# Second attention of a two-layer kernel: VectorE's and ScalarE's written-out steps put into loops of two batches

## What was changed

A function `looped` takes the place of `staged` for the four pipelines of the second attention on VectorE and ScalarE. It writes out the first steps (two, four or six of them, by the deepest lag) and the last ones, and runs the rest in a `Fori` loop whose body is two steps of the pipeline. Inside it the batch number is a register expression, so each semaphore count and each tile index that depends on the batch is one too. TensorE's, GpSimd's and SyncE's programs stay as they are. The lags of ScalarE's second pipeline are counted from 0 in place of 2, which leaves its order as it was.

```diff
+def looped(eng, stages):
+
+    deep = max(lag for _, lag in stages)
+    first = deep + deep % 2
+    for i in range(first):
+        for stage, lag in stages:
+            if i >= lag:
+                stage(i - lag, (i - lag) % 2, 0)
+    with eng.Fori(first // 2, NB // 2) as it:
+        for v in range(2):
+            for stage, lag in stages:
+                stage(it * 2 + (v - lag), (v - lag) % 2, 0)
+    for i in range(NB, NB + deep):
+        for stage, lag in stages:
+            if i - lag < NB:
+                stage(i - lag, (i - lag) % 2, 0)
...
-            staged([(copy_gram, 1)])
+            looped(act, [(copy_gram, 1)])
...
-            staged([(exponents, 2), (copy_product, 3), (scale_product, 4)])
+            looped(act, [(exponents, 0), (copy_product, 1), (scale_product, 2)])
...
-                    last = V.tensor_scalar(x2[u][:, j, :], xn1[:, t, 0:D], rrms[:, t:t + 1], None, ALU.mult)
+                    last = V.tensor_scalar(x2[u][:, j, :], one(xn1, t)[:, 0:D], some(rrms, t, 1), None, ALU.mult)
...
-                if b >= 2:
+                if not isinstance(b, int) or b >= 2:
                     scale_rows(b, u, "x2", "C")
 
-            staged([(next_rows, 0), (products, 2), (keep_norms, 3)])
+            looped(dve, [(next_rows, 0), (products, 2), (keep_norms, 3)])
...
-                    last = V.tensor_scalar(s_sb[:, t, :], bank[7 * u][:, j * D:(j + 1) * D], rrms[:, t:t + 1], None, ALU.mult)
+                    last = V.tensor_scalar(one(s_sb, t), bank[7 * u][:, j * D:(j + 1) * D], some(rrms, t, 1), None, ALU.mult)
...
-            staged([(scale_by_keys, 0), (scale_by_queries, 1), (normalise_weights, 2), (keep_result1, 5)])
+            looped(dve, [(scale_by_keys, 0), (scale_by_queries, 1), (normalise_weights, 2), (keep_result1, 5)])
```

## The computation

```python
def _L1_attn_ref(x, norm_weight, w_qkv, temperature, w_out):   # x: (16, 256, 128), 8 heads of 16
    ms = jnp.mean(x * x, axis=-1, keepdims=True)
    xn = x * jax.lax.rsqrt(ms + EPS) * norm_weight
    qkv = jnp.einsum('bnc,oc->bno', xn, w_qkv)
    qkv = qkv.reshape(b, n, 3, HEADS, DHEAD).transpose(2, 0, 3, 4, 1)
    q, k, v = (qkv[0], qkv[1], qkv[2])
    q = _l2norm(q) * jnp.exp(temperature)
    k = _l2norm(k)
    sim = jnp.einsum('bhin,bhjn->bhij', q, k)
    attn = jax.nn.softmax(sim, axis=-1)
    out = jnp.einsum('bhij,bhjn->bhin', attn, v)
    out = out.transpose(0, 3, 1, 2).reshape(b, n, HEADS * DHEAD)
    return jnp.einsum('bnc,oc->bno', out, w_out)
...
    xn = _layernorm(x, axis=-1)
    s = _L1_attn_ref(xn, ...)
    g = _silu(_L1_ffn_ref(xn, ...))      # four experts, the best two of each token
    x = x + s * g
```

## Where the time went without the edit

| what | value |
|---|---|
| time, median of three runs | 850.36 us |
| the profiled execution: own time, span | 847.78 us, 845.7 us |
| instructions | 16894 |
| TensorE (PE) busy | 711.0 us, 84% |
| VectorE (DVE) busy | 567.0 us, 67% |
| ScalarE (ACT) busy | 486.9 us, 58% |
| GpSimd (POOL) busy | 453.8 us, 54% |

### Profiler output for the unedited kernel

The page is one execution under the profiler, slowest core; times in us unless marked ns, Lnnn a source line. Parts: engine busy times, 40 slices in busy tenths (PEclk is TensorE's granted clock), DMA queues, the critical chain, the costliest instruction groups (busy, mean ns, idle before and its releaser), DMA issues. The chain is left out here.

```text
span 845.7 us, 16894 instructions
## 1 busy us (share of the span) xinstructions
PE 711.0 (84%) x5338; PEld 484.1 (57%) x5338; DVE 567.0 (67%) x1292; ACT 486.9 (58%) x919; POOL 453.8 (54%) x398
## 2 busy tenths in 40 slices
PE   0876698779999899978799999989997788999980
PEld 0651122223333233326699988879887777998870
DVE  7777989889899888953243447747736785553454
ACT  0662565458888788884355554767781155555550
POOL 7910444349999899993345444430004775554461
PEclk9997888779999999998899999999997979999995
DMA  8996550112323223224787796652000142777946
GB/s 245 321 286 194 164 164 23 49 46 84 95 84 91 76 85 94 72 90 145 220 238 219 233 280 214 208 162 76 1 1 23 55 174 61 225 227 224 293 137 189
DMA packets 112256, 124.08 MB, mean 147 GB/s; under 512 B 10560, under 2 KB 93168, under 8 KB 112208
## 3 DMA queue, kind: packets, MB, share of 16 engines
q1 hardware_dynamic: 104080, 106.71, 42.5%
q0 software_dynamic: 8128, 16.78, 5.6%
HBM read 82.50 MB, written 40.81 MB: 146 GB/s over the span
## 5 line engine op out<-in xcount | busy, mean ns | idle before, releaser
L685 POOL DMA_INDIRECT yg_dram<-work x138 | 136.8, 991 | 156.7 <-DVE work L1748 133.2
L1258 ACT ACTIVATE work<-wide,work 128x256 f32<-128x256 f32 x324 | 131.8, 473 | 112.5 <-PE wide L897 111.3
L1641 DVE TENSOR_REDUCE work<-wide 128x4 bf16<-128x1024 f32 x128 | 156.8, 1227 | 30.5 <-PE wide L776 29.9
L908 PE MATMUL wide<-work 128*128 128x128 f32 x1296 | 159.8, 278 | 0.0
L908 PEld LDWEIGHTS wide<-work 128*128 128x128 f32 x1296 | 154.1, 195 | 0.6
L897 PE MATMUL wide<-xT,work 128*128 128x256 f32 x552 | 133.2, 385 | 7.8 <-issue 6.2
L649 POOL TENSOR_TENSOR work<-work,biasT 128x1024 f32<-128x1024 f32 x32 | 75.8, 2369 | 70.8 <-ACT work L1196 70.1
L897 PEld LDWEIGHTS wide<-xT,work 128*128 128x128 f32 x552 | 100.7, 193 | 21.1 <-issue 8.8
L1203 ACT ACTIVATE yy<-yy 128x1024 f32<-128x1024 f32 x64 | 67.5, 1055 | 42.3 <-DVE yy L1650 37.6
L649 POOL TENSOR_TENSOR yy<-yy,biasT 128x1024 f32<-128x1024 f32 x32 | 76.0, 2375 | 29.4 <-ACT yy L1196 28.8
L770 PE MATMUL wide<-biasA,turnb 128*128 128x512 bf16 x256 | 85.0, 417 | 3.9 <-ACT bufC L1131 2.9
(11 more groups left out here) (288 smaller groups left out, 1181.0 us busy)
## 6 DMA issues: line engine op xcount, KB each, us to landing
work<-in_wcat SPq DMA_DIRECT2D x73, 578.0 KB, 4.0
work<-stk_dram SPq DMA_DIRECT2D x128, 96.0 KB, 2.7
xg_dram<-empty SPq DMA_DIRECT2D x35, 260.0 KB, 2.7
work<-xg_dram SPq DMA_DIRECT2D x69, 130.0 KB
stk_dram<-yy SPq DMA_DIRECT2D x16, 384.0 KB, 3.0
stk_dram<-yy SPq DMA_DIRECT2D x16, 256.0 KB, 3.1
yy<-yg_dram SPq DMA_DIRECT2D x8, 512.0 KB, 6.7
biasT<-ext_dram SPq DMA_DIRECT2D x1, 3072.0 KB, 15.0
```

The source lines that it names most:

```text
L685: g.indirect_dma_start(out=yg_dram[l], out_offset=bass.IndirectOffsetOnAxis(ap=yid[v][:, s_:s_ + 1].bitcast(u32), axis=0), in_=yb[u][:, s_ ...
L908: last = mm(YP[u][:, s_ * D:(s_ + 1) * D], hb[u][:, c, s_ * P:(s_ + 1) * P], wb[v][:, HID + c * D:HID + (c + 1) * D], start=(c == 0), stop ...
L1258: A(hb[u][:, c, :], bank[2 + 2 * u + c // 2][:, (c % 2) * TS:(c % 2 + 1) * TS], ACT.Gelu, bias=wb[v][:, bc:bc + 1]).then_inc(m["gelu"], 1)
L1641: V.tensor_reduce(nmax[:, :, 2 * place(t):2 * place(t) + 2].rearrange("p c e -> p e c"), wide[t % 2][:, :].rearrange("p (e c k) -> p e c k ...
```

## Timing with the edit

Change in run time: +0.24%.

| | before | after |
|---|---|---|
| time, median | 850.12 us (42 runs, 845.19 to 852.27) | 851.62 us (42 runs, 849.07 to 855.57) |
| ratio, 95% interval | | 1.0024 (1.0014 to 1.0033) |
| the profiled execution: own time, span | 847.78 us, 845.7 us | 851.25 us, 849.2 us |
| VectorE busy | 567.0 us | 569.8 us |
| instructions in the profile | 16894 | 17113 |

The kernel became slower, by 1.2 to 2.8 us (0.0014 and 0.0033 of 850.12) (the ratio is not exactly the quotient of the two medians). Single executions of either kernel scatter over some 7 us, so one pair of profiles can't be subtracted as a whole: the two spans differ by 3.5 us, of which 2.42 lie ahead of the second attention (its first pass starts at 645.52 us before and 647.94 us after), in code that is the same. What can be compared is the distance between steps inside a stage.

A forecast was written before the change was run, and what follows sets the result against it. VectorE was taken to limit the second pass, TensorE being busy throughout the first and the limit behind the second. Terms of 4.5 us (second pass) and 1.3 us (first), together 5.8 us, led to 856.0 us, between 850.0 and 865.0.

The forecast's parts named there:

- VectorE bounds the second pass: Second attention's second pass: VectorE is the limit, busy 16.22 of 18.00 us, a new batch each 1.75 us.
- a delay there reaches the end: After the second pass: TensorE begins the experts only after the last result, so the 5.8 us stays in the end.
- the term for the second pass: VectorE's second pass: register waits and operands add 0.4 us for each of eleven looped batches, 4.5 us.
- a bound of 0.17 us: Loop of the first experts: each register wait or operand costs under 0.17 us; fifteen would take 2.55 us a batch.
- the row behind the bound: First experts' loop: copy at 418.48 and step at 418.82, one register wait and one operand between, 0.34 us apart.
- The overlap: VectorE's second pass: at the bound, fifteen waits and operands exceed the batch by 0.8 us; half, 0.4 us, was counted.
- The term for the first pass: VectorE's first pass: ten waits and operands add 0.15 us for nine batches, 1.3 us; early halved-clock batches hide it.
- The way to a faster kernel: Whole kernel: register work overlaps execution entirely and smaller code spares an unseen fetch, for 848.5 us; chance of faster 0.13.

## Looking back

### Why the prediction had the direction right and the size wrong

The forecast was 856.0 us, 5.6 us above the 850.36 us known then; measured were 851.62 us against 850.12, a loss of 1.2 to 2.8 us. (The forecast's terms add up to 5.8 us, and eleven times 0.4 is 4.4, not 4.5; neither matters here.)

The main cause of the measured outcome is VectorE's second loop. Ten batches take 19.52 us in it and 17.53 when only this pass is written out again: 2.0 us. With that loop alone the kernel took 851.64 us against 848.97 before (ratio 1.0029, 1.0011 to 1.0046); with everything else in loops and this pass written out it took 849.7 us (ratio 1.0001, 0.998 to 1.0021). VectorE is the limit of that stage, and TensorE starts the experts only behind it, so the loss stays.

Point by point:

- That VectorE bounds the second pass, and that a delay there reaches the end, was right.
- The step that failed is the term for the second pass, 4.5 us. It let the fifteen register waits and operands of a batch, which are work of VectorE's sequencer (the part that waits, sets registers and branches), run behind the batch's steps, priced each at a bound of 0.17 us, so that they would take 2.55 us where the batch takes 1.75, and added half of the 0.8 us left over, 0.4 us, for each of eleven batches. Measured are 0.20 us for each of ten looped batches, 2.0 us. The price was wrong: it was counted by source expressions, but the built program has 16 register and branch instructions for two batches, not thirty and a branch, since most waits carry no instruction of their own and one register serves several places. They take 1.04 us a turn, so 0.52 us a batch, a fifth of the 2.55. Nor did the row behind the bound hold a price: its two steps, 0.34 us apart inside a loop, are 0.34 us apart where they are written out too (709.37 to 709.71 before the change).
- The overlap was wrong as well. The forecast compared sums over a whole batch: by that rule and the measured work nothing would have shown, since 0.52 us is far below 1.75. So that the kernel became slower, as forecast, is in part luck. What shows is local: 0.47 us of most turns, at the few steps where the sequencer's work comes late although it would fit into the batch.
- The largest piece of it needs branch and register operands together. With the operands made constant, the branch and the register waits kept, a turn took 3.49 us, the price of the written-out form. With the operands in registers, the sequencer sets those of the second result step only once the first executes, then turns the loop and sets those of the keys' step, and comes late: 0.77 us from result to keys in place of 0.53. A further 0.12 us at the body's first result is register work with no branch near. Some 0.1 us lies in small pieces. With a body of four batches the batches in its middle took 1.78 us against 1.75, all their register work included.
- The term for the first pass, 1.3 us, was too large too: two batches take 2.74 us against 2.65 there, so 0.09 us for each of the turns at full clock, under 0.6 us for six. Run times can't show so little: with this loop and ScalarE's two, and the second pass written out, the kernel was at 0.998 to 1.0021 of before.
- ScalarE's loops cost nothing that can be measured. It has slack beside VectorE (10.95 us busy of 18.00 before), and with its loops in place a batch of the second pass still took 1.75 us.
- The way to a faster kernel, by a spared fetch of code, did not show: with three of the four pipelines in loops, and so with shorter code, the kernel was at 1.0001 of before.

The page "Advanced Engine Details and Errata" of the Trainium skill gives about 108 ns for a compare-and-branch (Control Flow Timing). In this case's trace the record of one is 50 to 63 ns long on VectorE and 40 to 45 on ScalarE after the change. On VectorE it is 0.10 us from its start to the sequencer's next record, near the page's figure, only at the last branch of a loop, behind which the loop is left (0.47 once, with VectorE's program padded by 46 instructions); where the loop turns it is 0.19 to 0.20 us after the change, nearly twice the page's figure, and 0.16 to 0.33 in the other kernels. The measurement decides here. An estimate by the page's figure alone, five turns at 108 ns, would be 0.5 us for the second pass, far from the 2.0 measured, since the branch by itself is not what shows.

### What to carry to other kernels

A loop is paid for by the engine's sequencer, and only where the sequencer's work is not covered by what the engine executes. Count its instructions in the built program rather than in the source. Comparing their sum with a batch's time is not enough: here 0.52 us a batch stood beside 1.75 and 0.20 still showed. Look where the turn falls: a short step with register operands on either side of the branch, on the engine that limits the stage, was the dear place, while the same kind of loop on an engine with slack (ScalarE here) was free. With constant operands the cost was gone from the timeline, though that kernel leaves results out and only shows where the cost lies. A body of four batches made its middle ones nearly free (1.78 us against 1.75); the pass then cost 1.2 us more than written out instead of 2.0, which the run times don't resolve. The distance between steps in the timeline shows 0.03 us where the run times, with a scatter of 7 us, can't.

### What the runs showed of the hardware that was not expected

Early in both passes TensorE's clock is at 1.2 GHz, and it rises to 2.4 during them, at a moment that differs by 4 us between executions of the same code. Windows of the kernel after the change (the column behind the busy times is the granted clock, 0.50 for 1.2 GHz):

```profile
652.00:654.00 2.00, 2.00 (x10) 1.82 (x9) 0.83 (x4) 0.28 (x1) 1.39 (x3) 0.50 0.11 33
654.00:656.00 2.00, 2.00 (x13) 1.95 (x14) 1.18 (x6) 0.28 (x1) 1.70 (x2) 0.77 0.21 67
```

and of the kernel with only VectorE's second pass written out again, which is the same program up to that pass:

```profile
656.00:658.00 2.00, 2.00 (x10) 1.91 (x9) 1.02 (x5) 0.08 (x1) 1.70 (x2) 0.50 0.21 67
658.00:660.00 2.00, 2.00 (x13) 1.85 (x13) 0.92 (x5) 0.28 (x1) 1.39 (x3) 0.77 0.13 44
```

The clock rises at 654.9 us in one and at 658.9 in the other, although the second began this pass earlier (646.15 against 647.94), and TensorE was busy in all of the time from 650 us to the rise in both. A batch of the first pass takes 2.56 us at the low clock and 1.33 at the high one (written out). So in the one pair of profiles the first pass with what follows it to the start of the second was shorter after the change (30.59 us against 31.75), since the rise came 7 us into the pass instead of 10. The second pass, from its first keys' step to the first copy of the experts, was longer (33.80 against 32.10), although the clock rose nearly 2 us earlier into it. No run here shows that the change moved the rise.

Also not expected, and not explained: the same loop of the same 16 sequencer instructions took 3.97 us a turn in one kernel and 4.17 in another, with 0.19 and 0.27 us between the branch and the record behind it; and 46 instructions more at the start of VectorE's program changed that distance from 0.19 to 0.29 us in the loop of the first pass and made two of its batches 0.1 us longer.
